# The end of attention in a fused layer: order of the last projection products, and the bank and source of the last mean square

### What is the reference?

```python
A1 = jnp.where(causal, jnp.einsum('bhnd,bhmd->bhnm', Q1, K1) * scaling, -jnp.inf)
A2 = jnp.where(causal, jnp.einsum('bhnd,bhmd->bhnm', Q2, K2) * scaling, -jnp.inf)
attn = jax.nn.softmax(A1, axis=-1) - lam * jax.nn.softmax(A2, axis=-1)
O = jnp.einsum('bhnm,bhmd->bhnd', attn, V)               # 16 heads of 32
rms = jnp.sqrt(jnp.mean(O * O, axis=-1, keepdims=True) + EPS)
O = O / rms * rms_scale * (1.0 - LAMBDA_INIT)
Oc = O.transpose(0, 2, 1, 3).reshape(b, n, H * 2 * dh)
x = _layernorm(x + Oc @ Wo.T)                            # Wo: 256 x 512
# feed-forward part:
xn = rmsnorm(x, norm_gamma)
logits = jnp.einsum('bnd,esd->bnes', xn, rmsnorm(slot_embeds, slot_norm_gamma))
slots = jnp.einsum('bnd,bnes->besd', xn, jax.nn.softmax(logits, axis=1))
h = jax.nn.gelu(jnp.einsum('besd,edh->besh', slots, w1) + b1, approximate=False)
eo = jnp.einsum('besh,ehd->besd', h, w2) + b2
x = _layernorm(x + jnp.einsum('bmd,bnm->bnd', eo, combine))   # combine: softmax of logits over all slots
```

### What does the change do?

The last `MS` gets bank 4 for itself instead of bank 7, and the last `RT` (bank 7) waits for the copy out of that bank. `OS` of the last head group squares straight from PSUM, ahead of the copy `OC`, which waits for it. `WO` covers one tile instead of two. The order of the end of the list is new, and so are the fillers: none before the first three transposes, three before the last, five behind.

```diff
-FILLERS = (5, 2, 3, 0, 5)
+FILLERS = (0, 0, 0, 3, 5)
...
-        ("WR", 0, 0), ("WR", 1, 0), ("CR", b, 0), ("T", a, 0), ("CW", b, 0), ("T", a, 1), ("OC", p, 0), ("TE", a, 0),
-        ("CD", b, 0), ("TE", a, 1), ("T", a, 2), ("TE", a, 2), ("OS", p, 0), ("WR", 2, 0), ("T", b, 0), ("MS", p, 0),
-        ("MR", p, 0), ("T", b, 1), ("TE", b, 0), ("TE", b, 1), ("T", b, 2), ("PW", q, 0), ("PV", q, 0), ("TE", b, 2),
-        ("SQ", 0, 0), ("PV", q, 1), ("PV", q, 3), ("PV", q, 2), ("WR", 3, 0), ("WO", 0, 0), ("OC", q, 0), ("OS", q, 0),
-        ("RW", p, 0), ("MS", q, 0), ("RT", p, 0), ("MR", q, 0), ("WO", 0, 1), ("RX", p, 0), ("RW", q, 0), ("RT", q, 0),
-        ("WO", 1, 0), ("WO", 1, 1), ("RX", q, 0), ("WO", p, 0), ("WO", p, 1), ("WO", q, 0), ("WO", q, 1)]
+        ("WR", 0, 0), ("WR", 1, 0), ("CR", b, 0), ("T", a, 0), ("CW", b, 0), ("T", a, 1), ("CD", b, 0), ("TE", a, 0),
+        ("TE", a, 1), ("T", a, 2), ("TE", a, 2), ("WR", 2, 0), ("OC", p, 0), ("T", b, 0), ("OS", p, 0), ("T", b, 1),
+        ("TE", b, 0), ("TE", b, 1), ("MS", p, 0), ("MR", p, 0), ("T", b, 2), ("PW", q, 0), ("PV", q, 0), ("TE", b, 2),
+        ("SQ", 0, 0), ("PV", q, 1), ("RW", p, 0), ("PV", q, 3), ("PV", q, 2), ("WR", 3, 0), ("OS", q, 0), ("OC", q, 0),
+        ("WO", 0, 0), ("WO", 0, 1), ("MS", q, 0), ("RT", p, 0), ("MR", q, 0), ("WO", 0, 2), ("WO", 0, 3), ("WO", 1, 0),
+        ("RW", q, 0), ("RX", p, 0), ("RT", q, 0), ("WO", 1, 1), ("WO", 1, 2), ("RX", q, 0), ("WO", p, 0), ("WO", q, 0),
+        ("WO", p, 1), ("WO", q, 1), ("WO", 1, 3), ("WO", p, 2), ("WO", q, 2), ("WO", p, 3), ("WO", q, 3)]
...
-for step in ("MS", "RT"):
-    MISC_BANK[MISC.index((step, HG - 1, 0))] = BANKS[1]
+MISC_BANK[MISC.index(("MS", HG - 1, 0))] = BANKS[2]
+MISC_BANK[MISC.index(("RT", HG - 1, 0))] = BANKS[1]
...
                         pe.wait_ge(wide_ready, a + 1)
+                        if a == HG - 1:
+                            pe.wait_ge(o_copied, HG)
...
-                        for qt in range(2 * b, 2 * b + 2):
-                            last = mm(psum[:, qt, 0:D], on[:, a, P * qt:P * qt + P], w_o[:, a, :],
-                                      start=False, stop=a == HG - 1)
-                            if a == HG - 1:
-                                last.then_inc(wo_ready, 1)
+                        last = mm(psum[:, b, 0:D], on[:, a, P * b:P * b + P], w_o[:, a, :],
+                                  start=False, stop=a == HG - 1)
+                        if a == HG - 1:
+                            last.then_inc(wo_ready, 1)
...
-                        act.wait_ge(o_copied, a + 1)
+                        if a == HG - 1:
+                            act.wait_ge(o_ready, a + 1)
+                        else:
+                            act.wait_ge(o_copied, a + 1)
...
-                        ac(o_sq[a % 2][:], o_sb[a % 2][:], ACT.Square).then_inc(o_squared, 1)
+                        ac(o_sq[a % 2][:], o_bank if a == HG - 1 else o_sb[a % 2][:], ACT.Square).then_inc(o_squared, 1)
...
                         dve.wait_ge(o_ready, a + 1)
+                        if a == HG - 1:
+                            dve.wait_ge(o_squared, a + 1)
                         v.tensor_copy(o_sb[a % 2][:], o_bank).then_inc(o_copied, 1)
```

### Where does the old version spend its time?

The page is one execution under the profiler, slowest core; times in us unless marked ns, Lnnn a source line. Parts: engine busy times, 40 slices in busy tenths (PEclk is TensorE's granted clock), DMA queues, the critical chain, the costliest instruction groups (busy, mean ns, idle before and its releaser), DMA issues.

```text
span 247.8 us, 4451 instructions; the slowest of 8 cores (245.6 to 247.8 us)
## 1 busy us (share of the span) xinstructions
PE 218.1 (88%) x1590; PEld 182.0 (73%) x1590; DVE 193.6 (78%) x410; ACT 156.2 (63%) x446; POOL 74.5 (30%) x97
## 2 busy tenths in 40 slices
PE   0398587999999999999898999998997999999990
PEld 0382165687788777777876977787896999899990
DVE  2053637999999999998824488856999999999955
ACT  0110356999999999897861149839464698875000
POOL 6007300222113547418550190000000066393004
PEclk9999689999999999999999999999999999999997
DMA  6968959939715996000299800000098586000002
GB/s 87 340 201 215 183 154 194 164 141 183 188 55 132 184 395 234 1 3 0 79 324 294 323 4 1 0 3 0 3 336 311 171 336 208 0 0 3 0 4 85
DMA packets 10967, 34.28 MB, mean 138 GB/s; under 512 B 1600, under 2 KB 2624, under 8 KB 8640
## 3 DMA queue, kind: packets, MB, share of 16 engines
q1 hardware_dynamic: 10080, 31.17, 44.7%
q10 hardware_dynamic: 864, 2.82, 3.5%
HBM read 29.26 MB, written 4.72 MB: 137 GB/s over the span
## 4 chain that ended last, share of the span: by engine, by line
DVE 38%; PE 34%; DMA 11%; ACT 8%; issue 6%; POOL 2%; SPq 0%; POOLq 0%; DVEq 0%
DVE neg_max L981 9%; PE psum L537 5%; DVE w_lo L1107 5%; DMA qk_scr<-stage 4%; ACT prob L759 4%; DMA x_t<-in_x_t 4%; DVE h_hi L1099 3%; DVE max_run L1111 3%; DMA k_stack<-qk_scr 3%; DVE h_lo L1100 3%; PE psum L593 2%; PE psum L512 2%; DVE prob L1002 2%; PE psum L485 2%; DVE logits L1130 2%
## 5 line engine op out<-in xcount | busy, mean ns | idle before, releaser
L759 ACT ACTIVATE prob<-psum,neg_max 128x512 f32<-128x512 f32 (+3 forms) x128 | 66.5, 558 | 3.6 <-DVE neg_max L981 3.3
L981 DVE TENSOR_REDUCE neg_max<-psum 128x1 f32<-128x384 f32 (+1 forms) x96 | 44.1, 499 | 4.8 <-PE psum L522 4.1
L537 PE MATMUL psum<-ident,prob 128*128 128x128 f32 x320 | 42.7, 274 | 1.4 <-POOL prob L859 1.4
L512 PE MATMUL psum<-k_stack,q_stack 128*128 128x512 f32 (+3 forms) x128 | 37.0, 368 | 3.1 <-ACT prob L759 2.4
L537 PEld LDWEIGHTS psum<-ident,prob 128*128 128x128 f32 x320 | 35.9, 142 | 3.5 <-issue 3.0
L859 POOL TENSOR_TENSOR prob<-prob,weight 128x128 f32<-128x128 f32 (+1 forms) x32 | 15.8, 514 | 55.0 <-DVE weight L996 54.7
L675 PE MATMUL psum<-slots_t,w 128*128 128x128 f32 x256 | 30.0, 275 | 0.9 <-ACT slots_t L803 0.9
L759 ACT ACTIVATION_READ_ACCUMULATOR prob<-psum,neg_max 128x1 f32 x128 | 30.4, 238 | 0.0
L675 PEld LDWEIGHTS psum<-slots_t,w 128*128 128x128 f32 x256 | 29.3, 192 | 1.2 <-issue 1.1
L512 PEld LDWEIGHTS psum<-k_stack,q_stack 128*128 128x128 f32 x128 | 20.8, 191 | 10.0 <-ACT prob L759 5.9
L485 PE MATMUL psum<-x_t,w_qk 128*128 128x256 f32 x64 | 17.4, 410 | 10.0 <-DMA x_t<-in_x_t 10.0
(11 more groups left out here) (141 smaller groups left out, 469.5 us busy)
## 6 DMA issues: line engine op xcount, KB each, us to landing
w<-in_w SPq DMA_DIRECT2D x16, 1024.0 KB, 9.5
qk_scr<-stage SPq DMA_DIRECT2D x16, 256.0 KB
q_stack<-qk_scr SPq DMA_DIRECT2D x8, 256.0 KB, 5.4
k_stack<-qk_scr SPq DMA_DIRECT2D x8, 256.0 KB, 6.2
slot_raw<-in_slot ACTq DMA_DIRECT2D x1, 1024.0 KB, 13.0
q_stack<-qk_scr SPq DMA_DIRECT2D x8, 128.0 KB, 4.3
k_stack<-qk_scr SPq DMA_DIRECT2D x8, 128.0 KB, 7.1
b_sb<-in_b SPq DMA_DIRECT2D x1, 1024.0 KB, 10.7
```

What stands on the lines that cost most here:

```text
L512: mm(s_bank(n)[:, col:col + KEYS[qt]], q_stack[hg % 2][:, branch, a % GH, P * qt:P * qt + P], k_stack[hg % 2][:, a % GH, 0:KEYS[qt]], star ...
L537: last = mm(t_bank(n)[:, col + P * (qt - j):col + P * (qt - j) + P], prob[a % P_SLOTS][:, branch, P_COL[qt] + P * j:P_COL[qt] + P * j + P] ...
L759: last = ac(prob[a % P_SLOTS][:, branch, P_COL[qt]:P_COL[qt] + KEYS[qt]], s_bank(n)[:, col:col + KEYS[qt]], ACT.Exp, scale=-1.0, bias=neg_ ...
L981: last = v.tensor_reduce(neg_max[:, a, branch, qt:qt + 1], s_bank(n)[:, col:col + KEYS[qt]], AX.X, ALU.min)
```

### How long did it take before?

| what | before |
|---|---|
| time, median of 3 runs | 250.39 us (250.32 to 251.37) |
| profiled execution, its own time | 249.65 us |
| its span, slowest core | 247.8 us (cores 245.6 to 247.8) |
| TensorE matmul busy | 218.1 us, 88% |
| VectorE busy | 193.6 us, 78% |
| ScalarE busy | 156.2 us, 63% |
| granted TensorE clock, mean of that core | 0.980 |
| TensorE busy in 118.0 to 130.0 us | 11.59 of 12.00 us |
| TensorE busy in 133.1 to 135.7 us | 1.97 of 2.60 us |
| TensorE busy in 135.7 to 140.9 us | 5.20 of 5.20 us |

### Faster or slower?

The edit saved 0.68% of the run time.

The changed kernel takes 248.50 us (median of 20 runs), the kernel before 250.27 us in the 20 runs beside it: ratio 0.9932, 95% interval 0.9918 to 0.9946, so 1.8 us by the medians, 0.7% by the ratio. The profiled execution took 248.56 us. Times are medians of all executions; the ratios leave out the few that were clearly slower at a lower granted clock.

What follows compares the result with a forecast made beforehand. TensorE's program order was taken as the bound around the change. Idling 0.6 us and latency 0.1, the fourth statistic thus 1.65 us earlier with the tiles apart, less 0.3 for fillers: net 1.35, 250.4 - 1.35 = 249.0 us, range 248.3 to 250.2.

Steps and rivals of the forecast that it cites:

- The mechanism: Projection to logits: last transposes of 1/rms wait for nothing, and tiles finish apart so only the last remains; net 1.35 us.
- the idling: TensorE ahead of the last transposes of 1/rms: 0.63 us out of work, of which the new order gives back 0.6 us.
- the fillers: Three fillers ahead of the last transposes take about 0.7 us, some 0.4 idle anyway, so 0.3 us is lost.
- 0.1 us of latency: Around the last transposes of 1/rms: some 0.1 us given back in addition to the 0.6 us of idling.
- the window that was read: TensorE from 133.1 to 135.7 us in the kernel before: 1.97 us busy of 2.60, so 0.63 us of idling.
- The fourth statistic: Behind the last projection product: starts at about 140.2 instead of 141.86 us, 1.65 us earlier, as tiles finish apart.
- the tail: Normalisation behind the fourth statistic (scaling, transposes, ScalarE's rounding, logits at 145.78 us): hangs on that statistic and moves with it.
- What does not move: Reordering before 130 us moves nothing, TensorE being busy 11.59 of 12.00 us; nothing behind the logits waits for a transfer.
- The strongest way to the other side: Seven fillers gone, TensorE idles over 1 us around 141 to 142.5, clock falls, logits partly half speed: about 251.5 us; slower 0.05.

### Why was the prediction right, and which of its terms were mis-sized?

The forecast was 249.0 us, from a net gain of 1.35 us; the time is 248.5, from a gain of 1.60 us in the stretch between the first output projection product and the logits. The mechanism held, and its terms were mis-sized in both directions: the idling was 0.44 us larger than forecast and the fillers cost 0.16 us more. That the sum came within 0.25 us of the stretch is in part luck, as these two errors offset each other.

**Main cause of the outcome.** TensorE no longer runs out of work ahead of the last mean squares and the last transposes of 1/rms. With the four tiles ending together again and the old fillers put back, so that only this part of the change stood, the stretch was 13.71 us against 14.84 before: 1.13 of the 1.60 us. The second part is that the tiles finish apart, so that their statistics run under the remaining products: put into the kernel before alone it shortened the stretch to 14.25 us, by 0.59 us. Together they would make 1.72 us; the changed kernel has 1.60, so by difference the new fillers cost about 0.1 us and are no part of the gain. That is an estimate, as the changed kernel with the old fillers was not run.

**The idling (forecast 0.6 us and 0.1 us of latency, measured 1.14 us).** This is the term that was sized most wrongly. It was read as a window's length less its busy time, 2.60 - 1.97 us. The timeline of the kernel before, core 4, has the two waits (L593 projection, L570 mean squares, L577 transposes of 1/rms, L1020 reciprocal):

```profile
130.93 1.03 PE L593 MATMUL psum<-w_o,on 128*128 128x256 f32 x4
...
132.03 1.03 PE L570 MATMUL psum<-head_mean,o_sq 128*128 128x4 f32 x8
...
132.91 0.63 PE L577 MATMUL psum<-ident,inv_wide 128*128 128x128 f32 x4
...
133.38 1.03 PE L593 MATMUL psum<-w_o,on 128*128 128x256 f32 x4
...
134.19 0.25 DVE L1020 RECIPROCAL inv_rms<-last_rms 128x16 f32<-128x16 f32 x1
...
135.04 0.63 PE L577 MATMUL psum<-ident,inv_wide 128*128 128x128 f32 x4 [0.63 <-DVE inv_wide L1025]
```

Matmul ends in the trace are modelled: a projection record lasts 0.379 us on paper while the next can start 0.216 us later, so the tail of the last record ahead of a gap hides 0.16 us of it. From start to start the mean squares waited 0.24 us (130.93 + 4 x 0.216 = 131.79, start 132.03), ahead of the window that was read, and the last transposes 0.80 us (133.38 + 0.86 = 134.24, start 135.04). The eight mean-square records between took 0.88 us (132.03 to 132.91) instead of the changed kernel's 0.81. That makes 1.1 us, and nearly all of it is gone. With the square behind the copy again, its bank and the widening of the group before put back too, the stretch grew by 0.31 us; the forecast gave this 0.1. With the order on VectorE swapped back, the multiplication of the group before ahead of the last reciprocal, it grew by 0.35 us; the forecast did not name this swap, though the old trace has the reciprocal 0.6 us behind ScalarE's root (133.58 us). The remaining 0.47 us is a difference, and was not taken apart. The fifth projection product (0.43 us) put ahead of the transposes has a share in it, but the swap and the product fill the same wait of 0.80 us. An estimate from the changed kernel's timeline: the widened copy ends at 133.04 us, and the transposes started 0.14 us behind it in the kernel before; with four products TensorE would be free at 132.97 (133.40 - 0.43) and would wait about 0.2 us, so that taking the product back alone would cost that and not 0.47.

**The fourth statistic (forecast 1.65 us earlier, measured 2.08).** Its own part, 1.0 us behind the last product before and 0.06 after, was right (with the tiles together again it went back to 9.80 from 8.85 us); the rest of the error is the idling's, which moves this statistic too. But the statement that the tail hangs on this statistic and moves with it held only for the new fillers: there, tiles together cost 0.94 us. Under the old fillers TensorE's ten fillers and eight transposes need 3.10 us behind the last product, against 3.69 that the tail took, so no more than 0.59 us could be won from the same 0.95.

**The fillers (forecast 0.3 us lost, measured 0.46).** Without the three ahead of the last tile's transposes the stretch was 12.78 instead of 13.24 us. Their six records take 0.67 us, and the forecast took 0.4 of that for time in which TensorE would wait anyway. It waits only 0.2: the third tile's two transposes start at 140.64 us and are issued by 140.86, and VectorE has scaled the fourth tile at 141.02.

**What does not move.** Ahead of the stretch nothing moved: in the chain of waits, core 4 went from 118.41 to 130.46 us before and from 117.47 to 129.49 after, 12.05 and 12.02 us. Behind it, 102.0 and 101.9 us.

**The strongest way to the other side (the clock falls, 251.5 us).** The idling came, the fall did not: in the changed kernel's traced execution the gaps were 0.67 and 0.57 us by the profile's brackets, 1.24 in all (1.6 from start to start), and the granted clock stayed at 1.00 there on all eight cores. The fall is real, though. With the tiles ending together and the new fillers the gaps were 1.07, 0.35 and 0.56 us, the clock fell to 0.50 on two of eight cores, and their stretch was 0.8 and 1.1 us longer than on the other six. That kernel was no faster than the one before (ratio 0.9992), although six cores had a stretch 0.66 us shorter. Low mean clocks were more frequent in its untraced executions (below 0.975 in 24 of 72 readings, against 3 of 160 in the changed kernel), so falls probably took the gain, which is argued and not shown. With the old fillers put back the same order of tiles kept 1.00 through the stretch on all cores. So with the fewer fillers the tile order is also what kept the gaps short enough in the traced executions. The Trainium skill says of this gate, in "TensorE: Matmul & The Clock Gate", part 1 ("What's actually happening"), that the throttled state is the default and activity releases it, at half or full rate. This case agrees on the two levels, 0.50 and 1.00.

### What carries over to other kernels?

Size a gap of TensorE from start to start, with the issue interval of its records (0.216 us here), not from busy time: modelled ends hid 0.16 us of each of two gaps here, and a window laid around one gap missed the other, so 0.63 us was read where 1.1 was to be had. A chain of waits books such waits as matmul time (transposes of 0.22 us shown with 0.41). Where a short chain across engines holds the next products, look first at what stands ahead of it in each engine's order: a swap on VectorE cost 0.35 us when undone and the read straight from PSUM, with what goes with it, 0.31; one product more ahead of the wait filled the rest. Where dummy products keep the clock up, shorten the wait that they bridge before taking them out. Then look at all cores of more than one execution, as a fall on a few cores may cost the slowest one what the average core gained.

### What did the runs show of the hardware that was not expected?

Equal work on eight cores met the clock gate differently. With gaps of 1.07, 0.35 and 0.56 us between transposes, two cores of eight fell to a granted clock of 0.50 for about 3 us and six stayed at 1.00. In the kernel before, falls ahead of this stage came with longer idling. On core 4 TensorE was busy 0.00 us from 24 to 26 us and 0.35 from 26 to 28, with a granted clock of 0.61 in the second of these stretches. On core 7 the clock fell a second time (0.74 in 34 to 36 us, 0.50 in 36 to 38) behind one gap of 1.97 us. With the tiles ending together no gap was over 1.08 us, so a fall needs no single gap of 1.97 us. What decides between the cores was not settled.
